# When the first attention of a fused two-layer block may load what the stage before it stored

**Profile.** The page is one execution under the profiler, slowest core; times in us unless marked ns, Lnnn a source line. Parts: engine busy times, 40 slices in busy tenths (PEclk is TensorE's granted clock), DMA queues, the critical chain, the costliest instruction groups (busy, mean ns, idle before and its releaser), DMA issues. The chain is left out here.

```text
span 3317.3 us, 57690 instructions
## 1 busy us (share of the span) xinstructions
PE 2961.9 (89%) x15542; PEld 2354.9 (71%) x15542; DVE 2408.8 (73%) x4802; ACT 2094.6 (63%) x4247; POOL 1360.3 (41%) x1667
## 2 busy tenths in 40 slices
PE   6849899588899969979999899999999999799677
PEld 4636666477788857758787688888888888678444
DVE  6759999656676658767666189999999999534387
ACT  3448888331566636556666488888888888322255
POOL 3400000413000048246676277777777776331131
PEclk9979999799899989989999999999999999899899
DMA  5776564413877759865666523222233221566200
GB/s 184 245 158 157 140 157 109 120 48 137 278 262 263 232 159 300 208 180 154 175 175 200 187 88 95 93 91 76 90 95 93 93 93 45 173 234 206 71 23 29
DMA packets 403247, 490.88 MB, mean 148 GB/s; under 512 B 36388, under 2 KB 251828, under 8 KB 403092
## 3 DMA queue, kind: packets, MB, share of 16 engines
q1 hardware_dynamic: 391140, 440.31, 44.8%
q0 software_dynamic: 11952, 48.78, 4.2%
HBM read 312.69 MB, written 176.31 MB: 147 GB/s over the span
## 5 line engine op out<-in xcount | busy, mean ns | idle before, releaser
L2814 POOL TENSOR_SCALAR h_probs<-h_exp,h_rowsum_inv 128x512 f32<-128x512 f32 x512 | 357.5, 698 | 273.9 <-PE h_pT L2662 256.4
L2742 DVE TENSOR_REDUCE h_neg_max<-h_scores 128x1 f32<-128x512 f32 x512 | 349.4, 682 | 141.8 <-PE h_scores L2654 141.4
L2704 ACT ACTIVATE h_exp<-h_scores,h_neg_max 128x512 f32<-128x512 f32 x512 | 356.0, 695 | 108.8 <-DVE h_neg_max L2742 100.6
L2755 DVE TENSOR_TENSOR h_probsT_lo<-h_pT,h_probsT_hi 128x512 fp32r<-128x512 f32 x512 | 348.3, 681 | 0.0
L2662 PE MATMUL h_pT<-ident,h_probs 128*128 128x128 f32 x2048 | 306.2, 272 | 0.9 <-POOL h_probs L2814 0.8
L2662 PEld LDWEIGHTS h_pT<-ident,h_probs 128*128 128x128 f32 x2048 | 253.1, 139 | 69.9 <-POOL h_probs L2814 2.3
L2713 ACT CAST h_probsT_hi<-h_pT 128x512 fp32r<-128x512 f32 x512 | 301.1, 588 | 0.9 <-PE h_pT L2662 0.9
L2917 PE MATMUL k_acc<-k_w_hi,k_cat 128*128 (+1 forms) x512 | 202.4, 395 | 19.5 <-ACT k_cat L2901 16.2
L817 ACT ACTIVATE b_probs<-b_scores,b_neg_max 128x512 f32<-128x512 f32 x256 | 180.5, 705 | 39.9 <-DVE b_neg_max L845 39.6
L845 DVE TENSOR_REDUCE b_neg_max<-b_scores 128x1 f32<-128x512 f32 x256 | 173.7, 679 | 38.7 <-PE b_scores L768 38.7
L2677 PE MATMUL h_pO<-h_probsT_hi,n_lo 128*128 128x512 f32 x512 | 201.5, 393 | 0.0
(11 more groups left out here) (439 smaller groups left out, 9135.4 us busy)
## 6 DMA issues: line engine op xcount, KB each, us to landing
e_w_raw<-in_w SPq DMA_DIRECT2D x24, 1792.0 KB, 8.0
lnT<-g_out SPq DMA_DIRECT2D x160, 256.0 KB, 2.4
n_raw<-lnT SPq DMA_DIRECT2D x64, 512.0 KB, 5.2
e_w_raw<-in_w SPq DMA_DIRECT2D x24, 896.0 KB, 9.6
b_q_stack<-qk SPq DMA_DIRECT2D x64, 256.0 KB, 7.3
b_k_stack<-qk SPq DMA_DIRECT2D x64, 256.0 KB, 9.2
xq<-f_out SPq DMA_DIRECT2D x16, 1024.0 KB, 7.1
n_raw<-lnT SPq DMA_DIRECT2D x64, 256.0 KB, 5.3
```

The source lines that it names most:

```text
L2704: nc.scalar.activation(Pr[:, r % 4], pS[r % 2][:], ACT.Exp, bias=nmax[:, r % 4:r % 4 + 1], accum_out=rsum[:, r % 4:r % 4 + 1]).then_inc(ex ...
L2742: v.tensor_reduce(nmax[:, r % 4:r % 4 + 1], pS[r % 2][:], axis=AX, op=ALU.max, negate=True).then_inc(nmax_done.sem, 1)
L2755: v.tensor_tensor(PTl[:, br * HPG + h, :, bass.ts(q, P)], pT[r % 4][:], PTh[:, br * HPG + h, :, bass.ts(q, P)], ALU.subtract).then_inc(lo_ ...
L2814: nc.gpsimd.tensor_scalar(Pn[:, r % 4], Pr[:, r % 4], rinv[:, r % 4:r % 4 + 1], 1.0, ALU.mult, ALU.mult).then_inc(norm_done.sem, 1)
```

**Timings so far.**

| | us |
|---|---|
| median of 3 runs | 3321.41 |
| lowest and highest | 3314.15, 3323.13 |
| profiled execution | 3319.0 |
| its span | 3317.3 |
| first product of scores begins | 204.40 |
| PE idle before it | 39.24 |

**Computes.**

```python
x = x + jnp.tanh(g_xattn[0]) * _L0_xattn_ref(_layernorm(x, axis=-1), ctx_2048, ...)

def _L0_xattn_ref(x, cond, wq, bq, wkv, bkv, wp, bp):
    NUM_HEADS = 16
    def _qdq(x):
        s = jnp.maximum(jnp.max(jnp.abs(x), axis=-1, keepdims=True) / 127.0, 1e-08)
        return jnp.clip(jnp.round(x / s), -127.0, 127.0) * s
    q = _qdq(x) @ _qdq(wq).T + bq
    kv = cond @ wkv.T + bkv
    k, v = jnp.split(kv, 2, axis=-1)
    ...
    attn = jax.nn.softmax(jnp.einsum('bnhd,bmhd->bhnm', q, k) * scale, axis=-1)
    o = jnp.einsum('bhnm,bmhd->bnhd', attn, v).reshape(B, N, C)
    return _qdq(o) @ _qdq(wp).T + bp
```

**Change tried.** SyncE no longer waits at the end of the first stage for its stores; their semaphores live in an outer scope, and the loads of groups 0 and 1 of the attention wait for them: group 0 for the k and v stores of the first batch's four tiles and the first q stores, group 1 for all of them. The output weights and their scales are stored in the middle of the stage, in step 16 of its 23, and waited for at the end of the attention. The stacks of group 0 come in sixteen transfers, eight of 64 KB for the first head on a semaphore of their own, then eight of 192 KB for the other three. The first fill with zeros of `rows` by GpSimd waits for half of a group's units. Two tiles of the first stage are allocated later, which gives them other addresses. The outer scope adds one clearing of semaphores and one barrier at the end of the attention.

```diff
@@ l0_projections
-        wT = [m.sb("wqT", [P, KT, D], BF16), m.sb("wpT", [P, KT, D], BF16)]
...
-        wscale = m.sb("wscale", [P, 2 * KT])
...
+        wT = [m.sb("wqT", [P, KT, D], BF16), m.sb("wpT", [P, KT, D], BF16)]
+        wscale = m.sb("wscale", [P, 2 * KT])
...
-        sw_out, swq_in, w_out = m.sem("sw_out"), m.sem("swq_in"), m.sem("w_out")
+        sw_out, swq_in, w_out = m.sem("sw_out"), m.sem("swq_in"), written.w
...
-        q_stored, k_stored, v_stored = ([m.sem(f"{s}_stored{j}") for j in range(2)] for s in "qkv")
+        q_stored, k_stored, v_stored = written.q, written.k, written.v
...
-            sp.wait_ge(wint_done, 2)
-            sp.dma_start(t["sw0"][1].rearrange("(k p) -> p k", p=P), wscale[:, KT:],
-                         allow_slow_non_contiguous=True).then_inc(w_out, 16)
-            sp.wait_ge(w_copied, 2 * KT)
-            sp.dma_start(t["wp0T"].rearrange("(k p) c -> p k c", p=P), wT[1][:]).then_inc(w_out, 16)
-            sp.wait_ge(w_out, 32)
-            for r in range(2):
-                sp.wait_ge(v_stored[r], 16 * NT // 2)
-                sp.wait_ge(k_stored[r], 32 * NT // 2)
-                sp.wait_ge(q_stored[r], 32 * B // 2)
+                if s == WP_AT + 2 * KT + 2:
+                    sp.wait_ge(wint_done, 2)
+                    sp.dma_start(t["sw0"][1].rearrange("(k p) -> p k", p=P), wscale[:, KT:],
+                                 allow_slow_non_contiguous=True).then_inc(w_out, 16)
+                    sp.wait_ge(w_copied, 2 * KT)
+                    sp.dma_start(t["wp0T"].rearrange("(k p) c -> p k c", p=P), wT[1][:]).then_inc(w_out, 16)
@@ l0_attention
+        qk_first = m.sem("qk_first")
...
+            def load_stacks(n, r, heads, landed):
+                tok, ch = n // (H0 // HG0) * S, n % (H0 // HG0) * P
+                for w, stack, parts in ((0, Qs, (0, 0, 1, 1)), (1, Ks, (0, 1, 0, 1))):
+                    for slot, part in enumerate(parts):
+                        src = t["qk0"][w, part, bass.ds(ch, P), bass.ds(tok, S)].rearrange("(h p) t -> p h t", p=DH0)
+                        sp.dma_start(stack[slot * DH0:(slot + 1) * DH0, r, heads].bitcast(F32),
+                                     src[:, heads]).then_inc(landed, 16)
+
+            def inputs_written(n):
+
+                if n == 0:
+                    sp.wait_ge(written.q[0], 32)
+                for j in range(2):
+                    if n == 0:
+                        sp.wait_ge(written.k[j], 32 * BT // 2)
+                        sp.wait_ge(written.v[j], 16 * BT // 2)
+                    if n == 1:
+                        sp.wait_ge(written.q[j], 32 * B // 2)
+                        sp.wait_ge(written.k[j], 32 * NT // 2)
+                        sp.wait_ge(written.v[j], 16 * NT // 2)
...
-                for w, stack, parts in ((0, Qs, (0, 0, 1, 1)), (1, Ks, (0, 1, 0, 1))):
-                    for slot, part in enumerate(parts):
-                        src = t["qk0"][w, part, bass.ds(ch, P), bass.ds(tok, S)]
-                        sp.dma_start(stack[slot * DH0:(slot + 1) * DH0, r].bitcast(F32),
-                                     src.rearrange("(h p) t -> p h t", p=DH0)).then_inc(qk_in[r], 16)
+                if isinstance(n, int) and n < 2:
+                    inputs_written(n)
+                if isinstance(n, int) and n == 0:
+                    load_stacks(n, r, slice(0, 1), qk_first)
+                    load_stacks(n, r, slice(1, HG0), qk_in[r])
+                else:
+                    load_stacks(n, r, slice(0, HG0), qk_in[r])
...
+            sp.wait_ge(written.w, 32)
...
-                pool.wait_ge(s_done.sem, s_done.depth + k * UN)
+                pool.wait_ge(s_done.sem, s_done.depth + max(k * UN, UN // 2))
...
-                if r % UN == 0:
+                first = isinstance(i, int) and i == 0 and gb == 0
+                if r == 0 and first:
+                    pe.wait_ge(qk_first, QK_LOADS * 16)
+                if r == (QT if first else gb * UN):
                     pe.wait_ge(qk_in[gb], i * QK_LOADS * 16 + QK_LOADS * 16)
...
+class FirstOperands:
+    def __init__(self, m):
+        self.q, self.k, self.v = ([m.sem(f"{s}_stored{j}") for j in range(2)] for s in "qkv")
+        self.w = m.sem("w_out")
+
+def project_attend(nc, g, t):
+    with Mem(nc, "ab") as m:
+        written = FirstOperands(m)
+        l0_projections(nc, g, t, written)
+        l0_attention(nc, g, t, written)
```

More of the change, by code:

```diff
@@ L194, with l0_projections @@
 HG0 = P // DH0
-def l0_projections(nc, g, t):
+def l0_projections(nc, g, t, written):
     BT = S // P
@@ L667, in _, with l0_attention @@
                     q_transpose(s - 4)
-def l0_attention(nc, g, t):
-    QT = S // P
+def l0_attention(nc, g, t, written):
+    QT = BT = S // P
     UN = HG0 * QT
@@ L3422, in flamingo @@
     constants(nc, g, t)
-    l0_projections(nc, g, t)
-    l0_attention(nc, g, t)
+    project_attend(nc, g, t)
     l0_output(nc, g, t)
```

**Predicted.** A serial chain on transfers was taken to idle PE 39.24 us before the first scores. About 21 us ahead in attention, less 1 us barrier and about 2 us for the stores, saved 18: 3321.4 - 18 = 3303 us, range 3295 to 3312.

**Outcome.** The kernel needs nearly the same time, 0.45% less.

| | before | after |
|---|---|---|
| median, us | 3320.4 (7 runs) | 3305.97 (7 runs) |
| lowest and highest, us | 3314.15, 3323.13 | 3300.03, 3308.44 |
| span of the profiled execution, us | 3317.3 | 3304.4 |
| first product of scores begins, us | 204.40 | 184.85 |
| last product of scores begins, us | 578.5 | 565.1 |

The ratio of after to before is 0.9955, 95% interval 0.9944 to 0.9966: faster by 0.45%, some 15 us. (The difference of the two medians in the table is 14.4 us.)

A forecast was written before the change was run, and what follows sets the result against it.

The forecast's parts named there:

- Where the loads start: End of the first stage: last q store issue over at 169.1 us, the same 1.9 us barrier, loads start near 171.
- The first head: Start of attention: 0.5 MB queues behind q stores, needs some 2.4 us plus landing; first scores begin near 180 us.
- The price of the small stores in mid-stage: First stage: scales in 4-byte pieces hold up queues and the k and q stores behind them; about 2 us lost.
- The case against: Mid-stage: scales clog queues 9 us or more, stage ends 15 us or more later, 3325 us; 0.18 within 0.3%, 0.03 slower.
- The other three heads: Rest of group 0: 1.5 MB needs 7 us more plus remaining issues; head 1 starts near 188 instead of 209.6 us.
- The added barrier: The change's extra barrier, taken off the attention's lead: 1 us lost.

**Why the prediction was right in direction and too large.**

The main cause of the measured 15 us is that transfers which used to run one after another in front of the first scores now overlap or are gone from there. PE had no work for 39.24 us ahead of the first attention; now it waits 14.71 us for the first head and 5.64 us for the other three, 18.9 us less in all, and the first stage pays 5.0 us back by ending later. The sum, 13.9 us, is what the trace has at the attention's last scores (13.4 us earlier) to half a microsecond. Of the wait before, 16.3 us were the loads of group 0 (188.11 to 204.40), and some 10 us ahead of them the two small stores, the output weights and their scales, which landed at 186.2 us where the q store ahead of them had landed at about 175.9. The transfers of the kernel before (median us to landing) and its windows (busy us of PE, PEld, DVE, ACT, POOL; granted clock; share of busy transfer engines; GB/s):

```profile
sw<-a_wscale SPq DMA_DIRECT2D x1, 2.0 KB, 15.9
```

```profile
176.00:180.00 4.00, 0.00 (x0) 0.00 (x0) 0.00 (x0) 0.00 (x0) 0.00 (x0) 0.50 1.32 49
180.00:184.00 4.00, 0.00 (x0) 0.00 (x0) 0.00 (x0) 0.00 (x0) 0.00 (x0) 0.50 0.58 8
```

In these 8 us nothing was computed and little was moved, 49 and 8 GB/s. That the scales, in pieces of 4 bytes, fill this time more than the weights do is inferred from the runs in mid-stage, told below.

Piece by piece: with only the two small stores moved to mid-stage, the kernel gained 4 us (ratio 0.9989); with the loads also crossing the barrier, but group 0 whole, 8 us (0.9977); with the first head's operands apart, 15 us (0.9955).

One part of the change has no run of its own. Before, GpSimd's first fill of `rows` with zeros, 624 KB, went out at 188.84 us, among the loads that the first scores wait for; after the change it goes out at 200.54, when they have landed. At the 192 GB/s that the queues moved from 188 to 205 us in the kernel before, it fills them for some 3 us (an estimate). With only the two small stores moved it still went out among the loads (184.57), and with the loads crossing the barrier it did not (203.82), so the 4 us between these two measurements hold the crossing and the later fill together. The prediction put this at nothing.

**Where the loads start.** The prediction kept a barrier of 1.9 us and put the first load that long after the last q store's issue. It took 1.98 us. This held.

**The first head.** It was given 9 us from the first load's issue to the first scores (171 to 180); it took 8.25 us (176.60 to 184.85). This held too. In the changed kernel the loads go behind the q stores, which fill the queues until about 182 us; the windows of the changed kernel show the turn from stores to loads in the last column (busy us of PE, PEld, DVE, ACT, POOL; granted clock; share of busy transfer engines; GB/s):

```profile
177.00:180.00 3.00, 0.00 (x0) 0.00 (x0) 0.00 (x0) 0.00 (x0) 0.00 (x0) 0.50 1.05 405
180.00:183.00 3.00, 0.00 (x0) 0.00 (x0) 0.00 (x0) 0.00 (x0) 0.00 (x0) 0.50 0.91 270
183.00:186.00 3.00, 1.15 (x3) 0.83 (x3) 0.32 (x1) 0.00 (x0) 0.00 (x0) 0.50 0.89 172
```

**The price of the small stores in mid-stage: the term that was mis-sized.** The prediction said "about 2 us"; the stage ended 5.0 us later. The issue of the v store that stands just ahead of the small stores' new place tells their cost from what was late already:

| kernel | v store issued, us | last product ends, us | between |
|---|---|---|---|
| before | 143.99 | 165.16 | 21.2 |
| before, small stores in mid-stage | 143.98 | 169.66 | 25.7 |
| changed | 144.84 | 170.14 | 25.3 |
| changed, group 0 loaded whole | 144.08 | 170.38 | 26.3 |
| changed, small stores behind the attention's first loads | 143.48 | 164.62 | 21.1 |
| changed, scales in pieces of 16 bytes | 143.38 | 164.50 | 21.1 |

So 0.9 of the 5.0 us was there before the small stores were issued, and they cost 4 to 5 us. The mechanism was the one foreseen: the scales go out in 512 pieces of 4 bytes, take 10.7 us, the k stores behind them land late, and ACT waits 3.03 and 2.30 us for them instead of 0.65 us. With the scales in 128 pieces of 16 bytes at the same place, they landed in 3.7 us, the cost was gone, and the kernel took 3298.9 us (its outputs are wrong, as the third stage expects the scales in another order). With both small stores behind the attention's first loads the cost was gone too. The case against, that the scales clog the queues for 9 us or more and the stage ends 15 us or more later, had its condition come true, 10.7 us, but not its price: two steps waited, not every one. The rows that would have given the size stood in the profile before: the small stores landed at 186.2 us, some 10 us after the q store ahead of them (168.53 + 7.4 = 175.9), and ACT already waited 0.65 us for a k store without them, so the two buffers of k had next to no slack there.

The Trainium skill, "DMA: Bandwidth & Descriptors", Specifications, gives 512 bytes as the smallest transfer that reaches full rate and says that below it the transfer engines do read-modify-write. Read for the pieces of a transfer, this puts 4 and 16 bytes on the same side. The measured 10.7 us for 2 KB in pieces of 4 bytes and 3.7 us in pieces of 16 agree that such stores are slow beyond their bytes (512 KB of v took 2.8 us); no run here shows by which mechanism, nor where the limit lies.

**The other three heads.** The second head was forecast for 188 us, 17 us after the first load's issue; it started at 195.27, 18.7 us after it. The transfers moved 194 GB/s between 186 and 195 us, not the 220 of the window that the prediction took. In that window of the kernel before part of the 624 KB of zeros moved too, and the loads had no stores ahead of them; what makes the difference was not measured. With group 0 loaded whole the first scores started at 194.88, so the split into sixteen transfers slowed the group by 0.4 us at most. PE thus waited 5.64 us where the prediction implied about 3.

**The added barrier.** One microsecond was allowed. From SyncE's last store of the attention to its first load of the third stage's o tiles it was 4.2 us before (590.22 to 594.42) and 4.6 us after: 0.4 us. It hardly counts.

So the second head, forecast 21.6 us earlier than before (209.6 to 188), came 13.6 us earlier (208.84 to 195.27), 8 us short of the forecast: 5.0 us of late stage, of which 2 had been counted in a term of their own, 1.7 us of slower loads, 0.8 us because the second head of before stood at 208.84 and not at 209.6, and 0.6 us between the stage's last product and the first load. Beyond the attention nothing was gained or lost on the whole: the span is 12.9 us shorter.

**What to carry to other kernels.**

When a stage's end waits for stores that nobody reads next, move the waits to the first reader and look at what then stands first in the queue: here one head's 0.5 MB sufficed to start PE 10 us before the group was in. A transfer taken off the critical path is not free where it lands: before it is put among stores with two buffers, its landing time has to be compared with the slack of those buffers. Count its pieces, not its bytes: 2 KB in 512 pieces of 4 bytes took 10.7 us and held up the stores behind them, while 512 KB of weights at the same place, behind scales in 16-byte pieces, left the v stores at 2.9 us. And when a change has many parts, give each its own run: the later fill with zeros has none here, and its share of the gain is not known.

**What the hardware showed that was not expected.**

While the pieces of 4 bytes drain, the profile shows the transfer engines busy and few bytes moved. The windows of the changed kernel (busy us of each engine, granted clock, share of busy transfer engines, GB/s), and then of the kernel with pieces of 16 bytes:

```profile
150.00:153.00 3.00, 3.00 (x19) 2.20 (x17) 3.00 (x7) 0.36 (x1) 0.57 (x1) 1.00 1.67 61
153.00:156.00 3.00, 2.76 (x14) 2.00 (x13) 0.63 (x2) 0.73 (x2) 0.00 (x0) 1.00 0.78 56
156.00:159.00 3.00, 1.07 (x5) 0.56 (x3) 1.52 (x4) 1.19 (x2) 0.97 (x1) 1.00 0.87 180
159.00:162.00 3.00, 1.43 (x9) 1.19 (x10) 2.11 (x4) 0.59 (x1) 0.29 (x1) 0.70 1.05 325
```

```profile
150.00:153.00 3.00, 2.54 (x18) 1.76 (x18) 2.29 (x6) 1.81 (x4) 0.00 (x0) 1.00 1.02 356
153.00:156.00 3.00, 2.61 (x12) 1.82 (x10) 3.00 (x7) 0.36 (x1) 1.30 (x1) 1.00 1.04 371
```

In the changed kernel the scales are in the queues until 157 us (146.52 + 10.7), and for 6 us these moved 56 to 61 GB/s at a share of 1.67 and 0.78 (the view's mean can pass 1). With the 16-byte pieces, which had landed by 149 us (issued at 145.07), the same windows moved 356 to 371 GB/s at a share of 1.02 and 1.04. A busy share without the bytes beside it would have looked like a stage that moves much data. The last two windows of the first fence also show what the delay did to PE: it was busy for 1.07 of 3 us, and after that its granted clock was 0.70 of full speed on the mean of a window, between its two levels of 1.2 and 2.4 GHz. What part of the 5 us is the lower clock and what part is waiting was not measured apart.
